# Low parts of weights on other engines and at other times, and a cut mask product in layer B

## The diff under test

Four edits. The low parts of layer A's value weights are made on VectorE (`v_low`); those of the output, base and layer B's value weights stay on GpSimd, but the output weights' come behind the last early `peak_pieces` of layer A, and layer B's value weights' behind the low part of layer A's late turned tokens (`x2t_low`), with a wait for it. The load of the low-rank weights (`wl`) comes after the last early `peak_copy` of layer A. In layer B's peak scores the mask product over all 128 keys of the tile gives way to two, one for each half of the rows, over the own block of 64 keys alone; what is hidden outside that block comes from two more rows of keys and queries (`HIDE`), 98 rows in place of 96. The table of shifts is replaced whole, so that the order on every engine changes.

```diff
-PEAK = (ALIBI + 6, ALIBI)
+HIDE = 2
+PEAK = (ALIBI + 6, ALIBI + HIDE)
...
     for n in range(len(LOADS)):
-        add("load", (n,), "ACT", 0.38, [("in", "masks", 0) if n == 0 else ("vv", A, LATE, KC - 1) if LOADS[n] == "wb" else ("load", n - 1)], landing=...)
+        add("load", (n,), "ACT", 0.38, [("in", "masks", 0) if n == 0 else ("vv", A, LATE, KC - 1) if LOADS[n] == "wb" else ("load", n - 1)] +
+                ([("peak_copy", A, EARLY, GROUPS - 1)] if LOADS[n] == "wl" else []), landing=...)
...
-            add("w_low", (name, c), "POOL", 1.28, [(HIGH[name], name, c)])
+            when = [(HIGH[name], name, c)] + ([AFTER[name]] if name in AFTER else [])
+            add(LOW[name], (name, c), *(("POOL", 1.28) if LOW[name] == "w_low" else ("DVE", 0.68)), when)
...
+LOW = {"v_a": "v_low", "wo_a": "w_low", "base": "w_low", "v_b": "w_low"}
+AFTER = {"wo_a": ("peak_pieces", A, EARLY, GROUPS - 1), "v_b": ("x2t_low", A, LATE)}
...
-SHIFT = {...}
+SHIFT = {...}
...
                 elif name == "rows":
-                    sp.dma_start(strips(kt[B][PEAK[B]:ROWS[B]]), apart(c_rows_k[PEAK[A] - ALIBI:])).then_inc(F["rows_in_b"], 16)
+                    sp.dma_start(strips(kt[B][ALIBI:ROWS[B]]), apart(c_rows_k[ROWS[A] - ALIBI:])).then_inc(F["rows_in_b"], 16)
+                    sp.dma_start(strips(qt[B][ALIBI:PEAK[B]]), apart(c_tiles_q)).then_inc(F["rows_in_b"], 16)
...
                 name = "v_a" if l == A else "v_b"
-                pe.wait_ge(*done("w_low", name, c))
+                pe.wait_ge(*done(LOW[name], name, c))
                 split_product(("vv", l, t), xt_h[:, t], xt_l[:, t], name, c)
...
-                pe.matmul(dst[:, :, keys - P:], eye, mask_s[l][t].rearrange("p (j k) -> p j k", j=1).broadcast_to([P, columns, P]),
-                          start=False, stop=True, skip_group_check=True).then_inc(S["s"], 1)
+                mask = mask_s[l][t].rearrange("p (j k) -> p j k", j=1).broadcast_to([P, columns, P])
+                if l == B:
+                    first = keys - P + own(t).start
+                    for side in (0, OWN):
+                        ins = pe.matmul(dst[side:side + OWN, :, first:first + OWN], eye[:, side:side + OWN], mask[:, :, own(t)],
+                                        start=False, stop=True, skip_group_check=True, tile_position=(0, side))
+                    ins.then_inc(S["s"], 1)
+                    return
+                pe.matmul(dst[:, :, keys - P:], eye, mask, start=False, stop=True, skip_group_check=True).then_inc(S["s"], 1)
...
             def w_low(name, c):
                 high, low = parts[name]
                 pool.wait_ge(*done(HIGH[name], name, c))
+                if name == "v_b":
+                    pool.wait_ge(*done("x2t_low", A, LATE))
                 nc.gpsimd.tensor_tensor(low[:, c, :], whole[name][:, c, :], high[:, c, :], ALU.subtract).then_inc(S["w_low"], 1)
...
+            def v_low(name, c):
+                high, low = parts[name]
+                dve.wait_ge(*done("w_high", name, c))
+                nc.vector.tensor_tensor(low[:, c, :], whole[name][:, c, :], high[:, c, :], ALU.subtract).then_inc(S["v_low"], 1)
...
+    for t, p in enumerate(positions):
+        rows_k[ROWS[A] - ALIBI + t] = 0.0
+        rows_k[ROWS[A] - ALIBI + t, t] = np.where(p > p[own(t)].max(), -(2.0 ** 100), 0.0)
+        tiles_q[t, :, t] = 1.0
```

More of the change, by code:

```diff
@@ L114, in work @@
     for n in range(len(LOADS)):
-        add("load", (n,), "ACT", 0.38, [("in", "masks", 0) if n == 0 else ("vv", A, LATE, KC - 1) if LOADS[n] == "wb" else ("load", n - 1)], landing=5.0 if LOADS[n] == "wo_a" else 4.6 if LOADS[n] == "wb" else 2.1)
+        add("load", (n,), "ACT", 0.38, [("in", "masks", 0) if n == 0 else ("vv", A, LATE, KC - 1) if LOADS[n] == "wb" else ("load", n - 1)] +
+                ([("peak_copy", A, EARLY, GROUPS - 1)] if LOADS[n] == "wl" else []), landing=5.0 if LOADS[n] == "wo_a" else 4.6 if LOADS[n] == "wb" else 2.1)
     for n in range(len(LATE_LOADS)):
@@ L162, in work @@
             for c in range(KC):
-                add("vv", (l, t, c), "PE", 0.65, [("xt_low", l, t) if c == 0 else ("vv", l, t, c - 1), ("w_low", "v_a" if l == A else "v_b", c)],
+                add("vv", (l, t, c), "PE", 0.65, [("xt_low", l, t) if c == 0 else ("vv", l, t, c - 1), (LOW["v_a" if l == A else "v_b"], "v_a" if l == A else "v_b", c)],
                     take="products" if c == 0 else None)
@@ L264, in transfers @@
     return 1 if step[0] in ("peak_rows", "load", "late") else 0
-RINGS = ("st", "exp", "pv", "o_copy", "o_turn", "o_norm", "peak_pieces", "peak_turn", "peak_copy", "peak_rows", "load", "late", "in", "w_high", "late_high", "w_low")
+RINGS = ("st", "exp", "pv", "o_copy", "o_turn", "o_norm", "peak_pieces", "peak_turn", "peak_copy", "peak_rows", "load", "late", "in", "w_high", "late_high", "w_low", "v_low")
 OF_K_OR_Q = ("qk_bias", "qk", "qk_out", "qk_power", "qk_shift", "qk_norm", "turn", "lift", "piece_high", "high_a", "piece_rest", "piece_mid", "mid_a", "piece_low", "spread")
[L272 to L284, removed]
[6 rows of a table removed]
[L291 to L304, removed]
[3 rows of a table removed]
[L308 to L325, removed]
-         ("w_high", "wo_a", 0): -49.8, ("w_high", "wo_a", 1): -5.2, ("w_high", "wo_a", 2): -6.6,
-         ("w_high", "wo_a", 3): 63.0, ("w_low", "base", 0): -60.4, ("w_low", "base", 1): -25.9,
-         ("w_low", "base", 2): 53.4, ("w_low", "base", 3): 18.2, ("w_low", "v_a", 0): -66.0,
-         ("w_low", "v_a", 1): -35.5, ("w_low", "v_a", 2): -1.2, ("w_low", "v_a", 3): 7.7, ("w_low", "v_b", 0): 69.7,
-         ("w_low", "v_b", 1): -0.1, ("w_low", "v_b", 2): -29.2, ("w_low", "v_b", 3): -52.9,
-         ("w_low", "wo_a", 0): 44.3, ("w_low", "wo_a", 1): -12.7, ("w_low", "wo_a", 2): -1.8,
-         ("w_low", "wo_a", 3): 11.5, ("wo", 0, 0): 3.2, ("wo", 0, 1): 23.3, ("wo", 1, 1): 41.9,
-         ("wo_out", 0, 0): -5.0, ("wo_out", 0, 1): -12.4, ("wo_out", 1, 1): 14.0, ("x2_bias", 1, 0): -9.9,
[5 rows of a table removed]
-         ("xt_copy", 1, 0): -4.2, ("xt_copy", 1, 1): 9.1, ("xt_high", 0, 0): -37.1, ("xt_high", 0, 1): -39.7,
-         ("xt_high", 1, 0): -0.6, ("xt_high", 1, 1): -18.6, ("xt_low", 0, 0): 2.5, ("xt_low", 0, 1): 6.9,
-         ("xt_low", 1, 0): -166.5, ("xt_low", 1, 1): -3.8}
@@ new lines @@
+SHIFT = {("at", 0, 0): 0.7, ("at", 0, 1): -45.8, ("at", 1, 1): -38.4, ("at_copy", 0, 0): 74.5,
+         ("at_copy", 0, 1): 34.1, ("at_copy", 1, 1): 48.8, ("at_low", 0, 0): 60.4, ("at_low", 0, 1): -2.1,
+         ("exp", 0, 0): -6.1, ("exp", 0, 1): -94.0, ("exp", 1, 0): 7.2, ("exp", 1, 1): 4.3, ("ffn", 0, 0): 104.2,
+         ("ffn", 0, 1): -41.6, ("ffn", 1, 1): 46.1, ("ffn_low", 0, 0): -11.7, ("ffn_low", 0, 1): -22.7,
+         ("ffn_low", 1, 1): 33.8, ("ffn_out", 0, 0): 56.7, ("ffn_out", 0, 1): 20.7, ("ffn_out", 1, 1): 140.6,
+         ("h", 0, 0): -11.7, ("h", 0, 1): -116.0, ("h", 1, 1): -29.5, ("h_out", 0, 0): -77.2, ("h_out", 0, 1): -6.8,
+         ("h_out", 1, 1): 43.0, ("high_a", 0, 0, 0): 33.0, ("high_a", 0, 0, 1): -84.2, ("high_a", 0, 1, 0): -2.4,
+         ("high_a", 0, 1, 1): 74.0, ("hwt", 0, 0): -43.7, ("hwt", 0, 1): -23.6, ("hwt", 1, 1): 2.5,
+         ("hwt_copy", 0, 0): -63.1, ("hwt_copy", 0, 1): -122.2, ("hwt_copy", 1, 1): 5.5, ("in",): 3.4,
+         ("late",): -14.4, ("late_high", "base", 0): -9.3, ("late_high", "base", 1): 20.3,
+         ("late_high", "base", 2): 21.2, ("late_high", "base", 3): 54.6, ("late_high", "v_b", 0): 73.7,
+         ("late_high", "v_b", 1): 31.2, ("late_high", "v_b", 2): 26.5, ("late_high", "v_b", 3): 44.7,
+         ("lift", 0, 0, 0): -7.6, ("lift", 0, 0, 1): -55.4, ("lift", 0, 1, 0): -15.7, ("lift", 0, 1, 1): -5.3,
[5 rows of a table added]
+         ("ln2_stats", 1, 1): 15.8, ("load",): -1.1, ("mid_a", 0, 0, 0): -33.4, ("mid_a", 0, 0, 1): -104.9,
+         ("mid_a", 0, 1, 0): -26.7, ("mid_a", 0, 1, 1): -0.5, ("o_copy", 0, 0): -15.3, ("o_copy", 0, 1): -12.5,
+         ("o_copy", 1, 0): -5.5, ("o_copy", 1, 1): -24.6, ("o_norm", 0, 0): -27.9, ("o_norm", 0, 1): -0.4,
+         ("o_norm", 1, 1): 23.6, ("o_turn", 0, 0): 0.1, ("o_turn", 0, 1): -62.9, ("o_turn", 1, 1): -26.6,
+         ("peak_copy", 0, 0): 1.0, ("peak_copy", 0, 1): 37.6, ("peak_copy", 1, 0): 24.9, ("peak_copy", 1, 1): -12.0,
+         ("peak_pieces", 0, 0): 59.1, ("peak_pieces", 0, 1): -31.1, ("peak_pieces", 1, 0): -23.4,
+         ("peak_pieces", 1, 1): 11.2, ("peak_rows", 0, 0): 28.6, ("peak_rows", 0, 1): -32.7,
+         ("peak_rows", 1, 0): 36.0, ("peak_rows", 1, 1): -88.0, ("peak_turn", 0, 0): 46.6, ("peak_turn", 0, 1): -8.2,
+         ("peak_turn", 1, 0): -10.6, ("peak_turn", 1, 1): -13.5, ("piece_high", 1, 0, 0): 18.4,
+         ("piece_high", 1, 1, 0): -95.2, ("piece_high", 1, 1, 1): -18.8, ("piece_low", 0, 0, 0): 33.1,
+         ("piece_low", 0, 0, 1): 19.4, ("piece_low", 0, 1, 0): 12.9, ("piece_low", 0, 1, 1): -23.2,
+         ("piece_low", 1, 0, 0): -0.4, ("piece_low", 1, 1, 0): 9.7, ("piece_low", 1, 1, 1): 24.5,
```

(44 more changed lines are left out.)

## The computation

```python
x = x + attn_a(layernorm(x))   # layer A: 32 heads of 16, LayerNorm of q and k, clip, ALiBi, causal over 256
x = x + ffn(layernorm(x))      # base product + 8 experts of rank 16, the 2 best routed
x = x + attn_b(layernorm(x))   # layer B: q, k, v with bias, causal softmax within 256 tokens
x = x + ffn(layernorm(x))      # the same ffn weights

# the ffn
result = einsum('bnd,od->bno', x, W_base) + b_base
route_w = two best of softmax(einsum('bnd,ed->bne', x, W_gate)), normalized
h = einsum('bnd,erd->bner', x, A)
return result + einsum('bner,eor->bno', h * route_w[..., None], B)
```

## Baseline

| | before |
|---|---|
| median of 3 runs | 163.15 us (162.93 to 164.02) |
| the profiled execution's own time | 161.35 us |
| its span, slowest core | 159.5 us (cores 156.7 to 159.5) |
| TensorE matmul busy | 145.3 us (91%) |
| VectorE busy | 90.0 us (56%) |
| ScalarE busy | 60.0 us (38%) |
| GpSimd busy | 56.3 us (35%) |
| mean granted TensorE clock, core 0 | 0.805 |
| DMA | 18.10 MB |

### Profiler output for the unedited kernel

How to read it: one execution, slowest core, us unless ns; L and a number is a source line. 1 busy time by engine, 2 the same in 40 slices (tenths; PEclk the granted TensorE clock), 3 DMA queues, 4 the chain that set the end, 5 groups by cost and what they waited for, 6 DMA issues and landing times.

```text
span 159.5 us, 3183 instructions; the slowest of 8 cores (156.7 to 159.5 us)
## 1 busy us (share of the span) xinstructions
PE 145.3 (91%) x1185; PEld 98.7 (62%) x1186; DVE 90.0 (56%) x199; ACT 60.0 (38%) x137; POOL 56.3 (35%) x109
## 2 busy tenths in 40 slices
PE   6787999959789999999999669989999999999893
PEld 2324445837456676777885557979965446886471
DVE  1335498865955888853369990742255652033463
ACT  3205366371355426567600303052210247841310
POOL 1144089565664115763005933530005332000400
PEclk9998888875888888888888657888888888888887
DMA  5999628995371940019993000034761000000001
GB/s 159 191 306 303 115 50 226 271 209 150 88 229 56 241 175 2 6 18 339 311 268 134 0 4 0 0 92 110 191 170 33 6 6 2 7 4 0 0 0 66
DMA packets 12737, 18.10 MB, mean 113 GB/s; under 512 B 1818, under 2 KB 7842, under 8 KB 12466
## 3 DMA queue, kind: packets, MB, share of 16 engines
q1 hardware_dynamic: 10690, 14.38, 33.6%
q10 hardware_dynamic: 2032, 3.52, 7.8%
HBM read 12.06 MB, written 0.26 MB: 77 GB/s over the span
## 4 chain that ended last, share of the span: by engine, by line
PE 67%; issue 12%; DVE 6%; DMA 6%; SPq 3%; POOL 2%; ACT 2%; POOLq 0%
PE ps_pool L726 16%; PE ps_pool L761 8%; PE ps_pool L717 8%; PE ps_pool L792 7%; PE ps_pool L708 5%; PE ps_pv L843 5%; PE ps_pool L817 5%; DMA x<-tokens 4%; PE ps_pool L796 4%; PE ps_pool L820 3%; PE ps_pool L922 2%; DMA qt_a<-nmt 2%; PE ps_pool L900 2%; POOL ln_rstd L1092 1%; DVE ln_stats L1170 1%
## 5 line engine op out<-in xcount | busy, mean ns | idle before, releaser
L1256 DVE TENSOR_REDUCE pm<-ps_pool 128x2 f32<-128x512 f32 (+1 forms) x36 | 24.3, 690 | 11.5 <-PE ps_pool L796 11.1
L1062 ACT ACTIVATE pt<-ps_pool 128x512 f32<-128x512 f32 x36 | 20.3, 595 | 13.5 <-PE ps_pool L820 13.0
L717 PE MATMUL ps_pool<-w_qkv,xt 128*128 128x512 f32 x32 | 16.9, 678 | 1.3 <-ACT xt L965 1.3
L1092 POOL TENSOR_TENSOR ln_rstd<-ln_rstd,neg_half 128x1 f32<-128x1 f32 x7 | 5.3, 751 | 33.4 <-DVE ln_rstd L1174 18.9
L1118 POOL CAST nms<-pm 128x8 bf16<-128x8 f32 (+1 forms) x16 | 3.7, 228 | 33.0 <-DVE pm L1256 28.9
L761 PEld LDWEIGHTS ps_pool<-xt,w_qkv 128*128 128x128 f32 x96 | 13.2, 223 | 1.7 <-issue 1.5
L761 PE MATMUL ps_pool<-xt,w_qkv 128*128 128x128 f32 x96 | 13.4, 308 | 0.7 <-issue 0.7
L843 PE MATMUL ps_pv<-pt,v 128*17 128x128 f32 (+1 forms) x384 | 13.8, 272 | 0.0
L796 PE MATMUL ps_pool<-masks 128*128 128x256 bf16 (+1 forms) x36 | 13.0, 360 | 0.0
L792 PE MATMUL ps_pool<-kt_a,qt_a 102*128 102x128 bf16 (+1 forms) x64 | 10.8, 281 | 1.9 <-issue 1.9
L820 PE MATMUL ps_pool<-masks 128*128 128x256 bf16 (+1 forms) x36 | 12.5, 346 | 0.0
(11 more groups left out here) (150 smaller groups left out, 300.7 us busy)
## 6 DMA issues: line engine op xcount, KB each, us to landing
w_qkv<-wqkv SPq DMA_DIRECT2D x6, 512.0 KB, 8.4
w_qkv<-wnext SPq DMA_DIRECT2D x2, 1024.0 KB, 11.9
kt_a<-pieces_t SPq DMA_DIRECT2D x12, 128.0 KB, 3.7
qt_a<-pieces_t SPq DMA_DIRECT2D x12, 128.0 KB, 4.8
kt_b<-pieces_t SPq DMA_DIRECT2D x12, 128.0 KB, 2.4
w_qkv<-wfirst SPq DMA_DIRECT2D x4, 256.0 KB, 5.5
w_out<-wout ACTq DMA_DIRECT2D x1, 1024.0 KB, 8.2
w_base<-wbase ACTq DMA_DIRECT2D x1, 1024.0 KB, 8.7
```

The lines of the kernel that those rows point to most:

```text
L717: ins = pe.matmul(bank(*unit), a[:, c, :], w[:, c, :], start=c == 0, stop=c == KC - 1)
L1062: nc.scalar.activation(pt[:, k % PT_RING, :], bank("st", l, t, n), ACT.Exp, scale=HD ** -0.5).then_inc(S["exp"], 1)
L1256: nc.vector.tensor_reduce(pm[:, unit_no[(l, t)], columns * n:columns * (n + 1)], bank("s", l, t, n).rearrange("p (j k) -> p j k", j=column ...
```

## A guess before measuring

TensorE, busy 91% of the span, was taken to bound the kernel. Gains of 2.0, 1.1 and 0.3 us sum to 3.4 us; less 0.6 us for the new order, 163.15 - 2.8 = 160.3 us, range 158.3 to 162.6.

## On the chip

The edit cost 0.65% of the run time.

The change made the kernel 0.65% slower: 163.62 us against 162.94 us (medians of 20 runs each), ratio 1.0065, 95% interval 1.0035 to 1.0095. In some executions two or more cores are granted 0.95 to 0.99 of the clock in place of 0.81 and end earlier; ratios leave such executions out where there are others, so they differ a little from the quotient of two medians.

A forecast was written before the change was run, and what follows sets the result against it.

The forecast's parts named there:

- the later low-rank load: Load of the low-rank weights, placed later in layer A: counted as nothing.
- GpSimd's low parts slow VectorE at the seam of the layers: Between layers A and B: moving GpSimd's steps removes 0.8 + 0.8 + 1.0 us on VectorE, 2.0 us counted on the path.
- The mask product in halves: Layer B's peaks: half-width products at least partly side by side gain some 0.1 us on each of twelve, 1.1 us.
- Layer A's start: Casts fall from 1.38 to about 0.55 us; TensorE's gap of 1.87 us at 33.45 us may shrink by 0.3 us.
- The strongest opposing way: Layer A: VectorE falls behind, query pieces 2 us late, next normalization delayed, kernel 165 us; slower by over 1%: chance 0.07.
- The 0.6 us set aside for the new order: Whole kernel: the new order on every engine may shift waits, so 0.6 us of the gain is given back.

## Looking back

### Why the prediction was wrong

The forecast was 160.3 us, 2.8 us faster; the kernel became 0.65% slower, some 1.1 us.

The main cause is one line of the change, the load of the low-rank weights put behind the last early peak copy. The prediction said of it "the later low-rank load I count as nothing". That was the failing step. The loads are issued one after another on ScalarE's queue, so the bias rows (768 KB) and the base weights (1 MB), which come behind it, moved too: on one core from 49.2 and 51.1 us to 55.6 and 56.1 us. (It is this line that moves them: without it `order_of_work()` of the changed kernel lays both right behind the second early peak copy, ahead of all late ones.) At 55.91 us, between the two, the 6 KB of late peak rows are sent that TensorE needs next. They took 8.91 us to land, TensorE stood for 3.89 us, and on all cores for 0.8 to 3.9 us; in the kernel before no core waited for them. Proof from both sides: with the three loads moved like this and nothing else the old kernel took 168.65 us against 162.10 us (ratio 1.0389, interval 1.0335 to 1.0443); with them put back and all the rest of the change kept, the ratio is 0.9847 (0.9808 to 0.9885) in place of 1.0065. The loads' place is worth 2.2% in the changed kernel, about 3.5 us. That is a balance: the line also removed waits for the second early peak rows, of 0.4 to 1.6 us on three cores before the change and of 0.6 to 1.6 us on seven with the loads put back.

That transfers issued by different engines get in each other's way is in line with the Trainium skill ("DMA: Bandwidth & Descriptors", "Issuing engines are not separate DMA queues"): they end up on the same 16 DMA engines and interleave. The trace agrees: the loads went out from ScalarE's queue, the peak rows from SyncE's, and the small one landed after 8.91 us, where the same 6 KB took 1.90 us with none of the loads under way. No run shows which part of the transfer waited.

The wait costs more than its length. On the core with 3.89 us of it, mask products of 256 columns behind it held the path for 0.21 us each, 1.2 columns per ns, which is the lower clock level, until 68.65 us (the granted clock is 0.55 from 65 to 69 us and 0.81 from 69 us on); products of that size take 0.13 us otherwise. From 65.51 to 68.86 us that is 3.35 x (1 - 0.13 / 0.21) = 1.3 us more, an estimate from these rows.

Point by point:

- GpSimd's low parts slow VectorE at the seam of the layers, and moving them gives back 2.0 us: the first half is right, and the size came out right by other terms than the prediction's. From layer A's last output add to layer B's first key product the cores need 13.8 us in place of 15.7 us (medians); with that move alone the kernel is 1.0% faster (ratio 0.9898, 0.9851 to 0.9944). VectorE's three slow steps fell as forecast (the normalization from 1.33 to 0.55 us, the bias add from 1.47 to 0.68 us, the low part from 1.74 to 0.68 us), and nearly all of it was on the path: the late base products start 2.5 us earlier. Two effects that the prediction did not have came on top. The twelve base products take 3.0 us in place of 4.3 us, at the higher clock. And the slowing moved to routing steps (a comparison of 64 columns takes 1.20 us in place of 0.22 us), for which TensorE then waits 1.5 us on every core. That these two nearly cancel is luck. On the slowing itself the Trainium skill ("GPSIMD Engine Reference", "Specifications") says that GpSimd's interfaces to SBUF are shared with VectorE, with contention for instructions with two inputs in SBUF or in a two-port mode. The trace agrees in both directions: the add of two SBUF tensors was slow, while an add with one input in PSUM took 0.68 us at 87.95 us with GpSimd busy from 88.11 us.
- The mask product in halves gains 1.1 us: right in kind, its size too small. The mask alone gains 1.5% (0.9848, 0.9803 to 0.9894), 2.5 us. The halves run fully side by side, so a mask of 512 columns takes 0.13 us in place of 0.37 us and one of 256 columns 0.07 us in place of 0.23 us, where the prediction took 0.1 us off each; and the score products ahead of each lose 0.1 us too, which it did not have. This could be read before the change: the same mask product of 512 columns holds TensorE for 0.37 us between layer B's scores, which use half of its columns, and for 0.26 us between layer A's, which use all (at 50.25 us). The Trainium skill ("TensorEngine Tiling (Array Packing)", "Key Properties") says that a change of tiling mode drains TensorE; scores on half the columns and a mask on all of them change it twice a bank, and the trace agrees with that.
- Layer A's start gains 0.3 us: wrong in sign. The casts did fall, 1.38 to 0.43 us, and VectorE's work came out even. But TensorE's gap ahead of the first peak scores did not shrink (1.86 us after 1.87 us on one core), and they begin at 35.9 us in place of 34.1 us (medians). Why is open: VectorE's new order makes the early queries' low piece 1.0 us later (29.1 to 30.2 us), but with that piece made at 27.2 us the scores still began at 34.8 us.
- The strongest opposing way named VectorE falling behind and query pieces 2 us late. The pieces were 1.0 us late in the median core, but the larger loss was a transfer, which no sentence of the prediction weighed. The 0.6 us set aside for the new order was far too little.

In percent: the two gains alone, in the old kernel, give 2.4 (ratio 0.976, 0.9697 to 0.9824). The loads' place took 2.2. Between the two gains and the change with the loads put back (0.9847) some 0.9 are left, and as their intervals overlap this part is not shown beyond doubt. The traces don't place it either: behind layer A the stretches of the two are the same within 0.1 us, and the late output add, at 83.4 us with the loads put back, lies within the 82.3 to 83.5 us of the kernels with the old order. The later first peak scores, and waits for the second early peak rows on seven cores in place of two, are candidates.

### What to carry to other kernels

Where loads are issued in a chain, a wait put on one moves all behind it: look up, for each, which small transfer on the path is sent in the next ten microseconds, and keep the large ones well ahead of it or behind its landing; if a small one must go out between large ones, let it be one that nothing waits for. Price a GpSimd step also by what VectorE does under it, and put it under VectorE's slack: moved a few microseconds on, it slowed other steps, and TensorE waited for those. Count with a wait on TensorE also the slower products behind it. When a short product sits between products on half the array, price it by the distance of starts around it and not by its own columns.

### What the runs showed of the hardware

- 6 KB sent within 0.3 us of two loads of 1.75 MB in all took 5.8 to 8.9 us from issue to landing, by core, and 1.90 us with none of these loads under way.
- Two products of 256 columns on the two halves of TensorE's columns together took 0.13 us, half of the 0.26 us of one of 512 columns.
- A mask product of 512 columns held TensorE for 0.26 us between products on all its columns and for 0.37 us between products on half of them.
- A VectorE step of 64 columns took 1.20 us under a GpSimd subtraction of 512 columns and 0.22 us without. It began at 97.99 us and ended at 99.19 us, and GpSimd's step ended at 99.10 us (96.52 + 2.58): a short step seems to wait for the GpSimd step, and not to be slowed in proportion.
- After TensorE had stood for 3.89 us its granted clock was 0.55 over the next 4 us, 0.81 otherwise.
